# Local attention as (P x)(Wv Wo): normalised on GpSimd, turned by VectorE in square blocks, feed-forward one slot later

## The chip, the cores and the metric

The kernel runs on one core of one Trainium2 chip. The metric is device time in microseconds (us) from start to end of the program; lower is better. The figure shown for a kernel is the median of its runs; one more execution was taken with the hardware profiler, and all rows below are from that one.

## What is computed

`x` is 4 sequences of 512 tokens of width 128. First comes one causal attention layer with a learned position bias (stage A, which the change leaves alone), then 6 layers, each a local attention followed by a gated feed-forward network (FFN). Cut to what the change touches:

```python
def local_attention(q, k, v):            # 16 heads of 64, windows of 32 tokens
    bk2, bv2 = look(bk), look(bv)        # each window sees itself and the one before it
    sim = einsum('bhwie,bhwje->bhwij', bq, bk2) * 8.0
    attn = softmax(where(mask, -max, sim))
    return einsum('bhwij,bhwje->bhwie', attn, bv2)

def attn_layer(x, Wqkv, qs, ksc, Wo):
    q, k, v = split(x @ Wqkv)            # q, k: unit length, scaled, rotated
    return local_attention(q, k, v) @ Wo

for i in range(6):
    x = attn_layer(shift_tokens(x), ...) + x
    x = ffn_layer(shift_tokens(x), ...) + x   # layer norm, W1, a * gelu(gate), W2
```

## The kernel before, in words

Stage A takes the first fifth of the time. Stage B does the 6 layers. Its unit is a tile of 128 tokens. A batch is 4 tiles (one sequence) in one layer, so there are 24 batches, numbered i, of tiles t = 0 to 3; g = 4i + t numbers the 96 tiles. `pipeline` calls, on each engine apart, a function `slot(i, t)` for every tile in order and then for 8 more, and everything that the engine does stands in that function in a fixed order written by hand. Each engine works through its own list strictly in order, and waits on semaphores that other engines raise. In slot g the engines work on several tiles at once: `lagged(i, t, n)` is the tile n slots earlier, `live` says whether it exists.

A tile runs through the slots like this (lines of the kernel before):

- Slot g: TensorE projects q and k in four pieces j = 0 to 3 of 512 columns (`project`, L1070) into two alternating banks. ScalarE squares each piece (`square`, L1292), VectorE multiplies each by the cosine and the sine table (`rotate`, L1408; it waits until the piece is squared), GpSimd adds the two products (`add`, L1558). VectorE then sums the squares (`sum_squares`, L1417) and takes inverse roots in 12 small dependent steps (`inverse_norms`, ending at L183); GpSimd then multiplies q and k by them (`normalize`, L1567).
- Slot g+1: TensorE turns the four pieces (`turn_qk`, L1084), ScalarE copies them out.
- Slot g+2: mask and scores (L1133, L1144) into two banks; VectorE takes the row maxima off (`shift`, L1463 and L1465, once per bank); ScalarE does the exponentials. TensorE projects v (`project_v`, L1123), ScalarE copies it, and `move_v` lays it out by windows with 8 or 10 DMAs from SyncE's queue.
- Slot g+3: VectorE takes row sums and reciprocals (L1473, L1475). TensorE turns P (`turn_p`, 8 transposes), ScalarE copies it, TensorE multiplies by v (`product`, 64 small products, L1161), VectorE scales the result by the reciprocals at the end of the slot (`normalize_o`, L1483, two instructions).
- Slot g+4: TensorE turns the result (`turn_o`), ScalarE copies it, TensorE multiplies by Wo (`project_o`, L1173), VectorE adds it to y (`add_attention`, L1491).

The FFN of a batch follows two batches later: layer norm at t = 0 (statistics on VectorE; the scaling, L1347, at the end of ScalarE's slot), the three chunks of the hidden layer (`expand`, L1193, then gelu on ScalarE, L1340, then `gate` on VectorE, L1499) in t = 1 to 3, and `contract` (L1202) with `add_ffn` at the end of t = 3. ScalarE loads a function table twice per chunk (L1362), as gelu and exp don't share one.

On TensorE `project` of pieces 2 and 3 waits for the rotation that frees its bank, and between piece j and piece j+1 stands `turn_qk` of piece j of the tile before, which waits for GpSimd's `normalize`:

```python
                    if fed:
                        project(i, t, j)
...
                    if live(i, t, 1):
                        turn_qk(*lagged(i, t, 1), j)
```

Of the kernel before, what the change touches and what calls it, by code (L numbers as in the profile page):

```python
# [65 lines left out]
def window_masks():  # L66

    i = np.arange(P)[:, None] % WIN
    j = np.arange(2 * WIN)[None, :]
    inner = (j >= i) & (j <= i + WIN)  # L70
    first = inner & ((np.arange(P)[:, None] >= WIN) | (j >= WIN))
    return np.where(np.stack([inner, first], 1), 0.0, NEG).astype(mybir.dt.np(BF16))


def build(nc, a, out):

    ctx = ExitStack()
    with ctx:
# [9 lines left out]
        masks = keep("masks", [P, 2, 2 * WIN], BF16)  # L88
# [100 lines left out]
LN_STEPS = 4  # L189
# [760 lines left out]
def stage_b(nc, ctx, banks, a, out, x, ident, identb, masks, y, W, WF, tab, tab_base):  # L950

# [3 lines left out]
    def sem(name):  # L960
# [42 lines left out]
    rot, ssqd, newt, mxd, subd, sumd, invd, onorm, resid, lnc, gtd, yd = (
        sem(n) for n in ("rot_products", "sums_of_squares", "rsqrt_steps", "row_max", "scores_shifted",
                         "row_sums", "inverse_sums", "o_normed", "attn_added", "ln_steps", "gated", "ffn_added"))

    cleared, added, normd, ycd, tabs = (
        sem(n) for n in ("cleared", "rot_added", "qk_normed", "y_copied", "tables"))
    vp_ld = [sem("vp_loaded_even"), sem("vp_loaded_odd")]
    xs_ld, wa_ld, wf_ld, next_ld = (sem(n) for n in ("xs_loaded", "attn_weights", "ffn_weights", "next_ffn_weights"))  # L1010
# [672 lines left out]
```

## Time and profile before

| | |
|---|---|
| median of 3 runs | 2200.41 us (2199.84 to 2203.24) |
| the profiled execution, its own time | 2204.84 us |
| its span, first to last instruction | 2203.1 us |
| mean granted TensorE clock | 0.979 of full |
| busy: TensorE 2024.7, VectorE 1806.2, ScalarE 1412.3, GpSimd 1096.8 us | 92, 82, 64, 50 % |

A row of the time line is: start in us, duration in us, engine, line, operation, output and inputs with shapes, how many instructions; in brackets the time that the engine sat idle before it and who ended the wait. PE is TensorE, DVE VectorE, ACT ScalarE, POOL GpSimd. The clock was below full only while stage A starts and in the last slices of the span. Matmul ends are modelled, so that a busy TensorE need not be one at its peak. The start-to-start distance of two rows is what an instruction occupies its engine for; a duration also holds the latency at its end.

### The profile page before, as it was taken

How to read it: one execution, taken by the hardware profiler on the slowest of the kernel's cores; microseconds unless marked ns; L12 is line 12 of the kernel's file. 1: busy time of each engine (PE TensorE's matmuls, PEld its weight loads, DVE VectorE, ACT ScalarE, POOL GpSimd, SP SyncE). 2: the span in 40 equal slices, each digit the busy share in tenths (PEclk: the TensorE clock that was granted, in tenths of full speed). 3: DMA queues.
4: the chain of work that ended last, by engine and by line, in shares of the span. 5: the costliest groups of instructions: out<-in, count | busy, mean ns of one | idle time of the engine just before them, and what ended most of it. 6: DMA issues, size and time to landing. Idle time of an engine off the chain costs nothing. (4 is left out here: it accounts for less than half of the span.)

```text
span 2203.1 us, 81865 instructions
## 1 busy us (share of the span) xinstructions
PE 2024.7 (92%) x33762; PEld 1350.7 (61%) x33762; DVE 1806.2 (82%) x4122; ACT 1412.3 (64%) x2941; POOL 1096.8 (50%) x1163
## 2 busy tenths in 40 slices
PE   5899998589999999999999999999999999999984
PEld 4555655356666666666666666666666666666662
DVE  4667776698888888888988888888988888898862
ACT  3766675255776667666766676666766676667663
POOL 0555554365555555555555555555555555555520
PEclk8999999799999999999999999999999999999997
DMA  4100000023222223322232222322223222222220
GB/s 131 60 1 1 1 1 1 1 57 100 75 75 64 63 61 108 74 62 62 58 114 73 68 62 66 109 70 70 59 65 111 61 68 65 62 73 62 67 74 24
DMA packets 116056, 136.80 MB, mean 62 GB/s; under 512 B 50388, under 2 KB 63064, under 8 KB 114920
## 3 DMA queue, kind: packets, MB, share of 16 engines
q1 hardware_dynamic: 113080, 129.31, 22.1%
q8 instruction: 270, 4.42, 0.9%
q10 hardware_dynamic: 2608, 2.26, 0.3%
q14 instruction: 98, 0.80, 0.1%
HBM read 23.87 MB, written 1.09 MB: 11 GB/s over the span
## 5 line engine op out<-in xcount | busy, mean ns | idle before, releaser
L1567 POOL TENSOR_TENSOR b_qk<-b_qk,b_rn 128x512 f32<-128x512 f32 x384 | 388.7, 1045 | 552.4 <-DVE b_rn L183 552.4
L1558 POOL TENSOR_TENSOR b_qk<-b_rot 128x512 f32<-128x512 f32 x384 | 487.0, 1277 | 243.1 <-DVE b_rot L1408 242.9
L1408 DVE TENSOR_TENSOR b_rot<-bank,tab 128x1024 f32<-128x1024 f32 x384 | 462.8, 1221 | 140.1 <-ACT b_sq L1292 136.5
L1070 PE MATMUL bank<-W,b_xT 128*128 128x512 f32 x768 | 411.3, 618 | 8.5 <-DVE b_rot L1408 7.1
L1292 ACT ACTIVATE b_sq<-bank 128x512 f32<-128x512 f32 x384 | 230.2, 600 | 224.2 <-PE bank L1070 222.5
L1084 PEld LDWEIGHTS bank<-ident,b_qk 128*128 128x128 f32 x1536 | 187.0, 142 | 170.9 <-issue 152.3
L1084 PE MATMUL bank<-ident,b_qk 128*128 128x128 f32 x1536 | 236.6, 277 | 9.3 <-POOL b_qk L1567 8.7
L641 POOL TENSOR_TENSOR pr<-pr,rinv 128x128 f32<-128x128 f32 (+3 forms) x256 | 175.0, 723 | 139.6 <-DVE rinv L864 139.6
L1417 DVE TENSOR_REDUCE b_ssq<-b_sq 128x16 f32<-128x1024 f32 x192 | 224.2, 1208 | 0.0
L1123 PE MATMUL bank<-W,b_xT 128*128 128x512 f32 x384 | 211.9, 634 | 12.5 <-DVE b_rot L1408 12.4
L1321 ACT ACTIVATE b_v<-bank 128x512 f32<-128x512 f32 x192 | 114.8, 598 | 152.2 <-PE bank L1123 152.2
L1144 PEld LDWEIGHTS bank<-b_kT,b_qT 64*32 64x32 f32 x12288 | 135.7, 105 | 119.9 <-issue 119.8
L1173 PE MATMUL bank<-W,b_oT 128*128 128x128 f32 x1536 | 207.0, 281 | 0.9 <-ACT b_oT L1327 0.9
L1173 PEld LDWEIGHTS bank<-W,b_oT 128*128 128x128 f32 x1536 | 185.9, 191 | 11.4 <-ACT b_oT L1327 1.1
L1362 ACT ACT_TABLE_LOAD x144 | 184.8, 1283 | 2.6
L796 ACT ACTIVATE pr<-pr,negm 128x256 f32<-128x256 f32 (+3 forms) x256 | 140.3, 551 | 66.4 <-DVE negm L840 66.4
L1161 PE MATMUL bank<-b_vp,b_pT 64*32 64x64 f32 x12288 | 167.4, 224 | 16.8 <-DVE b_gT L1499 13.6
L1144 PE MATMUL bank<-b_kT,b_qT 64*32 64x64 f32 x12288 | 167.6, 224 | 6.7 <-issue 6.7
L840 DVE CUSTOM_DVE_ANT_0 pr<-bank,bias,nsn 128x256 f32<-128x256 f32 (+3 forms) x256 | 125.5, 546 | 55.6 <-PE bank L677 55.6
L1161 PEld LDWEIGHTS bank<-b_vp,b_pT 64*32 64x32 f32 x12288 | 134.3, 105 | 56.3 <-DVE b_gT L1499 29.3
L1070 PEld LDWEIGHTS bank<-W,b_xT 128*128 128x128 f32 x768 | 122.1, 192 | 59.8 <-issue 33.3
L1193 PE MATMUL bank<-b_hT,WF 128*128 128x512 f32 (+1 forms) x288 | 142.6, 619 | 16.5 <-ACT b_hT L1355 12.5
(162 smaller groups left out, 3426.0 us busy)
## 6 DMA issues: line engine op xcount, KB each, us to landing
b_vp<-b_v SPq DMA_DIRECT2D x576, 128.0 KB
b_vp<-b_v SPq DMA_DIRECT2D x336, 64.0 KB
W<-in_L_ffn_Wqkv SPq DMA_DIRECT2D x6, 1536.0 KB, 8.1
bias<-bias_rows SPq DMA_DIRECT2D x4, 1024.0 KB, 9.6
W<-in_L_ffn_Wo SPq DMA_DIRECT2D x6, 512.0 KB, 7.9
b_xs<-y SPq DMA_DIRECT2D x24, 128.0 KB
b_xs<-y SPq DMA_DIRECT2D x24, 127.0 KB
WF<-b_next_WF SPq DMA_DIRECT2D x5, 537.0 KB, 4.0
```

The costliest lines, as they stand in the source:

```text
L1070: pe.matmul(PJ[j % 2][:, :], xT[:, t * P:(t + 1) * P], cols(W, i, WSZ, O_QKV + 512 * j, 512), start=True, stop=True).then_inc(qk_mm, 1)
L1084: last = pe.transpose(TR[j % 2][:, q * P:(q + 1) * P], qk[:, t % 2, j, q * P:(q + 1) * P], ident[:, :])
L1123: pe.matmul(PJ[j][:, :].rearrange("p (q d) -> p q d", d=DH), xT[:, t * P:(t + 1) * P], w[:, j], start=True, stop=True).then_inc(v_mm, 1)
L1144: last = pe.matmul(SC[e][rows, q * 2 * WIN:(q + 1) * 2 * WIN], qT[half, t % 2, q, rows], kT[half, q, at:at + 2 * WIN], start=False, stop=True,
L1161: last = pe.matmul(OB[e][rows, q * DH:(q + 1) * DH], pT[half, q, rows], vp[half, t % 2, w, q * DH:(q + 1) * DH], start=True, stop=True)
L1173: last = pe.matmul(TR[1][:, 0:P], oT[:, q, :], w[:, q * P:(q + 1) * P], start=q == 0, stop=q == PAIRS - 1)
L1292: act.activation(sq[:, j, :], PJ[j % 2][:, :], ACT.Square).then_inc(sq_ev, 1)
L1362: act.activation(one[:, 1 + kind:2 + kind], one[:, 0:1], ACT.Exp if kind else ACT.Gelu).then_inc(tables_in, 1)
L1408: dve.tensor_tensor(rot2[:, j % 2, :, :].rearrange("p k (h d) -> p k h d", d=DH), PJ[j % 2][:, :].rearrange("p (h d) -> p h d", d=DH).unsq ...
L1417: dve.tensor_reduce(ssq[:, t % 2, HEADS * part:HEADS * (part + 1)], sq[:, 2 * part:2 * part + 2, :].rearrange("p j (h d) -> p (j h) d", d=DH),
L1558: pool.tensor_tensor(halves(qk[:, t % 2, j, :]), halves(rot2[:, j % 2, 0, :]), halves(rot2[:, j % 2, 1, :])[:, :, ::-1, :], ALU.add).then_ ...
L1567: pool.tensor_tensor(half, half, scale, ALU.mult).then_inc(normd, 1)
```

## The change

- The v projection, `move_v` with its DMAs, `turn_p` on TensorE, `product`, `turn_o`, `normalize_o` and `project_o` go. Since P(xWv)Wo = (Px)(Wv Wo) head by head, TensorE multiplies P by the tile itself (`mix`: 8 products of 32 rows by 512 columns, four row groups of the array, into banks 0 to 3, those of `project` and `turn_qk`); ScalarE copies the four results (`copy_z`, at the start of the next slot); `attend` multiplies by the folded matrices (16 products of 128 columns, into one of the FFN's two banks).
- The tile by windows comes from `turn_windows` (2 transposes) and `copy_windows`.
- The folded matrices of a layer are made ahead in 4 pieces (`turn_values`, `copy_values`, `fold_values`, `copy_folded`): for the first layer in batch 0, for the others at t = 1 of the four batches of the layer before (batches 1 to 20).
- P is scaled by GpSimd before it is used (`normalize_p`, one 128 x 1024 instruction, after `copy_y` and ahead of `add`), and turned by VectorE in 32 x 32 blocks (`turn_p`, one 128 x 1024 instruction, ahead of `sum_squares`).
- The row sums become one instruction. `rot2` has four buffers instead of two. The mask is put in by 8 products of 32 rows.
- FFN: statistics at t = 0 as before; the scaling on ScalarE at t = 1 between pieces 1 and 2; `turn_xn` at t = 2; the chunks at t = 2, t = 3 and t = 0 of the next batch, their table loads and gelu inside the slot's row of squares; `contract` at t = 1 after piece 1, `add_ffn` at t = 1 ahead of `turn_p`. The FFN weights alternate between two tensors. The pipeline has 4 slots more. `expand_after` puts the first chunk behind piece 2 and the others behind piece 1.

```diff
@@ TensorE @@
+            def mix(i, t):
+
+                g = NT * i + t
+                if live(i, t, -3):
+                    pe.wait_ge(rot, 4 * (g + 3) + 4)
+                if live(i, t, -2):
+                    pe.wait_ge(tr_ev, 4 * (g + 2) + 4)
+                pe.wait_ge(xw_ev, g + 1)
+                pe.wait_ge(ptd, g + 1)
+                for back in range(2):
                     for w in range(NWIN):
                         rows = slice(WIN * w, WIN * w + WIN)
+                        last = pe.matmul(Z[w][:, :].rearrange("p (h n) -> p h n", h=HEADS), xw[rows, t, back, :],
+                                         pT[rows, :, 1 - back, :], start=back == 0, stop=back == 1)
+                last.then_inc(z_mm, 1)
...
+            def attend(i, t, f, fold):
...
+                wait(pe, z_ev, NWIN * (g + 1))
+                wait(pe, resid, g)
...
+                if f:
+                    pe.wait_ge(ge_ev, 3 * f[0] + f[1] + 1)
...
             def slot(i, t):
                 g = NT * i + t
+                f, fold = ffn_at(i, t), fold_at(i, t)
                 for j in range(4):
...
                     if live(i, t, 1):
                         turn_qk(*lagged(i, t, 1), j)
+                    if t == 1 and j == 1 and live(i - 3):
+                        contract(i - 3, g)
+                    if f and j == expand_after(f[1]):
+                        expand(*f, g)
+                    if fold and j == 1:
+                        turn_values(*fold, g)
+                    if fold and j == 2:
+                        fold_values(*fold)
                 if live(i, t, 4):
+                    attend(*lagged(i, t, 4), f, fold)
+                if f:
+                    pe.wait_ge(gtd, 3 * f[0] + f[1] + 1)
+                if t == 1:
+                    wait(pe, yd, i - 2)
+                if live(i):
+                    wait(pe, xw_ev, g)
+                    if live(i, t, -1):
+                        turn_x(*lagged(i, t, -1))
+                    turn_windows(i, t)
                 if live(i, t, 3):
+                    mix(*lagged(i, t, 3))
@@ ScalarE @@
             def slot(i, t):
+                f, fold = ffn_at(i, t), fold_at(i, t)
+                if live(i, t, 4):
+                    copy_z(*lagged(i, t, 4))
                 for j in range(4):
+                    if fold and j == 3:
+                        copy_folded(*fold)
                     if live(i):
                         square(i, t, j)
-                    if j == 0 and live(i - 2) and t == 1:
+                    if t == 2 and j == 0 and live(i - 2):
                         copy_xn(i - 2)
                     if live(i, t, 1):
                         copy_qk(*lagged(i, t, 1), j)
...
+                    if fold and j == 1:
+                        copy_values(*fold)
+                    if t == 1 and j == 1 and live(i - 2):
+                        layernorm(i - 2)
+                    if f and j == expand_after(f[1]):
+                        load_table(3 * f[0] + f[1], 0)
+                    if f and j == expand_after(f[1]) + 1:
+                        gelu(*f)
+                if f:
+                    load_table(3 * f[0] + f[1], 1)
                 if live(i, t, 2):
                     for e in range(2):
                         exponentials(*lagged(i, t, 2), e)
@@ VectorE @@
+            def turn_p(i, t):
+
+                g = NT * i + t
+                dve.wait_ge(pnd, g + 1)
+                wait(dve, z_mm, g)
+                dve.transpose(pT[:, :, :, :].rearrange("p h b n -> p (h b n)"),
+                              pr[:, t % 2, :, :, :].rearrange("p q e k -> p (q e k)")).then_inc(ptd, 1)
...
-                if live(i, t, 3):
-                    normalize_o(*lagged(i, t, 3))
@@ GpSimd @@
+            def normalize_p(i, t):
+                pool.wait_ge(invd, NT * i + t + 1)
+                p = pr[:, t % 2, :, :, :].rearrange("p q e k -> p (q e) k")
+                pool.tensor_tensor(p, p, rinv[:, :].unsqueeze(2).broadcast_to([P, HEADS, 2 * WIN]),
+                                   ALU.mult).then_inc(pnd, 1)
```

**VectorE at the end of a slot and the start of the next.** Before, with the statistics done, the order was this (L1483 `normalize_o`, L1491 `add_attention`, L1473 and L1475 row sums and reciprocals, L1408 `rotate`):

```order
L183 SCALAR_TENSOR_TENSOR b_rn<-b_nt,b_rn 128x32
L1483 TENSOR_TENSOR b_o<-bank,b_rinv 128x8x64 x2
L1491 TENSOR_TENSOR y<-bank,y 128x128
L1473 TENSOR_REDUCE b_rsum<-b_pr 128x8 x2
L1475 RECIPROCAL b_rinv<-b_rsum 128x16
L1408 TENSOR_TENSOR b_rot<-bank,tab 128x1024 x2
```

Now (L1486 is `add_ffn`, L1465 the turning of P, L1398 the sums of squares, L184 the last step of the inverse roots, L1472 `add_attention`, L1389 `rotate`):

```order
L1486 TENSOR_TENSOR y<-bank,y 128x512
L1465 STREAM_TRANSPOSE b_pT<-b_pr 128x1024
L1398 TENSOR_REDUCE b_ssq<-b_sq 128x16 x2
...
L184 SCALAR_TENSOR_TENSOR b_rn<-b_nt,b_rn 128x32
L1472 TENSOR_TENSOR y<-bank,y 128x128
L1454 TENSOR_REDUCE b_rsum<-b_pr 128x16
L1458 RECIPROCAL b_rinv<-b_rsum 128x16
L1389 TENSOR_TENSOR b_rot<-bank,tab 128x1024 x2
```

The two instructions of `normalize_o` no longer stand between the inverse roots and the rotations; the turning of P stands ahead of the sums of squares.

**TensorE at t = 1 of a batch**, pieces 1 and 2 of the projection (L1078) with `turn_qk` (L1089), now:

```order
L1078 MATMUL bank<-W,b_xT 128x512
L1089 MATMUL bank<-ident,b_qk 128x128 x4
L1202 MATMUL bank<-b_WF_odd,b_gT 128x128 x12
L1160 MATMUL bank<-ident,W 128x128 x2
L1078 MATMUL bank<-W,b_xT 128x512
L1089 MATMUL bank<-ident,b_qk 128x128 x4
L1169 MATMUL bank<-W,b_wvT 128x128 x4
L1078 MATMUL bank<-W,b_xT 128x512
```

Before, `contract` (L1202) stood at the end of t = 3, behind all four pieces; now it stands, with the first half of a fold piece (L1160), between pieces 1 and 2.

**ScalarE in the same slot**, now (L1272 `square`, L1285 `copy_qk`, L1328 `copy_values`, L1311 the scaling of the layer norm):

```order
L1291 ACTIVATE b_zT<-bank 128x16x32 x4
L1272 ACTIVATE b_sq<-bank 128x512
L1285 ACTIVATE b_qT<-bank 128x512
L1272 ACTIVATE b_sq<-bank 128x512
L1285 ACTIVATE b_qT<-bank 128x512
L1328 ACTIVATE b_wvT<-bank 64x2x128 x2
L1311 ACTIVATE b_xn<-b_xs,b_nmean,b_rn 128x128 x4
L1272 ACTIVATE b_sq<-bank 128x512
L1285 ACTIVATE b_kT<-bank 128x4x128
L1335 ACTIVATE b_vo<-bank 128x512
```

Before, the four instructions of the scaling stood at the end of the slot t = 0, behind the exponentials; now they stand, behind `copy_values`, ahead of the square of piece 2.

## Rows read from the trace of the kernel before

**Rows 1.** The page: busy time, share of the span and instructions by engine.

```profile
PE 2024.7 (92%) x33762; PEld 1350.7 (61%) x33762; DVE 1806.2 (82%) x4122; ACT 1412.3 (64%) x2941; POOL 1096.8 (50%) x1163
```

**Rows 2.** Windows: 1000 to 1500 us; length, busy by engine, clock granted, DMA share, GB/s.

```profile
1000.00:1500.00 500.00, 481.65 (x9143) 326.54 (x9144) 442.31 (x875) 338.21 (x640) 266.12 (x259) 1.00 0.28 75
```

**Rows 3.** Time line, DVE, one slot (t = 2).

```profile
1000.10 1.27 DVE L1473 TENSOR_REDUCE b_rsum<-b_pr 128x8 f32<-128x512 f32 x2
...
1002.13 2.35 DVE L1408 TENSOR_TENSOR b_rot<-bank,tab 128x1024 f32<-128x1024 f32 x2 [0.48 <-ACT b_sq L1292]
...
1005.12 0.69 DVE L1465 TENSOR_TENSOR b_pr<-bank,b_mx 128x512 f32<-128x512 f32 x1
1005.90 1.22 DVE L1408 TENSOR_TENSOR b_rot<-bank,tab 128x1024 f32<-128x1024 f32 x1
1007.45 1.22 DVE L1408 TENSOR_TENSOR b_rot<-bank,tab 128x1024 f32<-128x1024 f32 x1 [0.33 <-ACT b_sq L1292]
1008.59 0.74 DVE L1499 SCALAR_TENSOR_TENSOR b_gT<-bank,WF,b_gel 128x512 f32<-128x512 f32 x1
...
1010.57 2.33 DVE L1417 TENSOR_REDUCE b_ssq<-b_sq 128x16 f32<-128x1024 f32 x2
...
1015.62 1.29 DVE L1483 TENSOR_TENSOR b_o<-bank,b_rinv 128x512 f32<-128x512 f32 x2
1016.83 0.28 DVE L1491 TENSOR_TENSOR y<-bank,y 128x128 f32<-128x128 f32 x1
1017.03 1.27 DVE L1473 TENSOR_REDUCE b_rsum<-b_pr 128x8 f32<-128x512 f32 x2
```

**Rows 4.** Time line, DVE: reciprocals of slots 4, 8, 12, 84, 96; last attention add.

```profile
469.48 0.25 DVE L1475 RECIPROCAL b_rinv<-b_rsum 128x16 f32<-128x16 f32 x1
...
532.77 0.25 DVE L1475 RECIPROCAL b_rinv<-b_rsum 128x16 f32<-128x16 f32 x1
...
606.14 0.25 DVE L1475 RECIPROCAL b_rinv<-b_rsum 128x16 f32<-128x16 f32 x1
...
1898.76 0.25 DVE L1475 RECIPROCAL b_rinv<-b_rsum 128x16 f32<-128x16 f32 x1
...
2113.53 0.25 DVE L1475 RECIPROCAL b_rinv<-b_rsum 128x16 f32<-128x16 f32 x1
...
2160.09 0.29 DVE L1491 TENSOR_TENSOR y<-bank,y 128x128 f32<-128x128 f32 x1 [2.33 <-PE bank L1173]
```

**Rows 5.** The page, DVE: one sum of squares over 1024 elements.

```profile
L1417 DVE TENSOR_REDUCE b_ssq<-b_sq 128x16 f32<-128x1024 f32 x192 | 224.2, 1208 | 0.0
```

**Rows 6.** Time line, POOL, across the end of a slot.

```profile
1015.67 4.05 POOL L1567 TENSOR_TENSOR b_qk<-b_qk,b_rn 128x512 f32<-128x512 f32 x4 [5.63 <-DVE b_rn L183]
1020.66 2.51 POOL L1558 TENSOR_TENSOR b_qk<-b_rot 128x512 f32<-128x512 f32 x2 [0.71 <-DVE b_rot L1408]
```

**Rows 7.** Time line, PE: turn and project, a chunk, contract.

```profile
1017.93 0.66 PE L1084 MATMUL bank<-ident,b_qk 128*128 128x128 f32 x4
1018.42 1.02 PE L1070 MATMUL bank<-W,b_xT 128*128 128x512 f32 x2
...
1019.72 1.88 PE L1193 MATMUL bank<-b_hT,WF 128*85 128x512 f32 x4
...
1031.68 2.86 PE L1202 MATMUL bank<-WF,b_gT 128*128 128x128 f32 x24
```

**Rows 8.** Groups by line and form, ACT, 400 to 2150 us: busy, mean ns.

```profile
L1292 ACT ACTIVATE b_sq<-bank 128x512 f32<-128x512 f32 x384 | 230.2, 600 | 224.2 <-PE bank L1070 222.5
```

**Rows 9.** Time line, ACT: the layer norm's scaling, and gelu.

```profile
1052.70 1.65 ACT L1347 ACTIVATE b_xn<-b_xs,b_nmean,b_rn 128x128 f32<-128x128 f32 x4 [1.07 <-DVE b_nmean L1439]
...
1061.23 0.69 ACT L1340 ACTIVATE b_gel<-bank,WF 128x512 f32<-128x512 f32 x1
```

**Rows 10.** Groups by line and form, POOL, stage A: a row scaled by its sum.

```profile
L641 POOL TENSOR_TENSOR pr<-pr,rinv 128x512 f32<-128x512 f32 x56 | 58.5, 1044 | 0.0
```

**Rows 11.** Time line, PE, stage A: products that use half the array's rows each.

```profile
289.55 1.77 PE L677 MATMUL bank<-kT_a,qT_a 64*128 64x512 f32 x8
```

More of the change, by code:

```diff
@@ L188 @@
 RN_STEPS = 1 + RSQRT_STEPS
-LN_STEPS = 4
+LN_STEPS = 3
 NORM_STEPS = 3 + RSQRT_STEPS + 1
@@ L1003, in stage_b @@
[L1003 to L1010, printed above, removed]
+    qk_mm, tr_mm, s_mm, z_mm, wo_mm, xn_mm, ga_mm, y2_mm, xt_mm, xw_mm, fw_mm, fm_mm = (
+        sem(n + "_filled") for n in ("qk", "qkT", "scores", "mixed", "attended", "xnT", "ffn", "y2", "xT", "windows",
+                                     "wvT", "vo"))
@@ L1157, in product @@
                     for w in range(NWIN):
                         rows = slice(WIN * w, WIN * w + WIN)
-                        for e in range(2):
-                            half = slice(DH * e, DH * e + DH)
-                            last = pe.matmul(OB[e][rows, q * DH:(q + 1) * DH], pT[half, q, rows],
-                                             vp[half, t % 2, w, q * DH:(q + 1) * DH], start=True, stop=True)
-                if pairs[-1] == PAIRS - 1:
-                    last.then_inc(o_mm, 1)
@@ new lines, in mix @@
+                last.then_inc(z_mm, 1)
+            def attend(i, t, f, fold):
+                g = NT * i + t
+                wait(pe, z_ev, NWIN * (g + 1))
+                wait(pe, resid, g)
+                if i % NB == 0 and t == 0:
+                    pe.wait_ge(vo_ev, NB * (i // NB + 1))
+                if f:
+                    pe.wait_ge(ge_ev, 3 * f[0] + f[1] + 1)
+                if fold:
+                    pe.wait_ge(vo_ev, NB * fold[0] + fold[1] + 1)
+                for h in range(HEADS):
+                    last = pe.matmul(OB[0][:, 0:P], zT[:, h, :], vo[:, (i // NB) % 2, h, :], start=h == 0,
+                                     stop=h == HEADS - 1)
+                last.then_inc(wo_mm, 1)
@@ new lines, in turn_values, with fold_values @@
+            def turn_values(layer, piece, g):
+                n = NB * layer + piece
+                wait(pe, wa_ld, attn_ready(layer))
+                wait(pe, resid, g - 4)
+                wait(pe, vo_ev, n)
+                for k in range(2):
+                    c = O_QKV + 2 * INNER + (2 * piece + k) * P
+                    last = pe.transpose(OB[0][:, k * P:(k + 1) * P], cols(W, NB * layer, WSZ, c, P), ident[:, :])
+                last.then_inc(fw_mm, 1)
+            def fold_values(layer, piece):
+                pe.wait_ge(fw_ev, NB * layer + piece + 1)
+                for k in range(2):
+                    wo = cols(W, NB * layer, WSZ, O_WO + (2 * piece + k) * P, P)
+                    for e in range(2):
+                        last = pe.matmul(OB[0][:, (2 * k + e) * P:(2 * k + e + 1) * P], wvT[:, k, e, :], wo,
+                                         start=True, stop=True)
+                last.then_inc(fm_mm, 1)
```

441 lines of the change are left out of this document (167 added, 274 removed).

## The prediction, as it was put on record

> **What bounds the kernel now.** I read the page first: TensorE is busy 92% of the span, VectorE 82% [rows 1]. That names TensorE, but its ends are modelled, so I went on to a stretch in the middle, where the clock is granted in full and VectorE is busy 442 of 500 us, 88% [rows 2], and then to VectorE's time line. In a slot (t = 2) it runs nearly without a gap from one row-sum to the next, 1000.10 to 1017.03, 16.93 us [rows 3]; the named waits are 0.48 and 0.33 us, both for a square on ScalarE. Start to start: row sums and reciprocal end in rotations of 1.14 us each (1007.45 to 1008.59), a gate, two pairs of maximum and subtraction, then 5.05 us of sums of squares and inverse roots (1010.57 to 1015.62), 1.21 us of `normalize_o` (1015.62 to 1016.83), 0.20 of the attention add. Taking the named waits and 0.28 us of small gaps off, the slot holds 15.84 us of VectorE work. So VectorE's own list sets the pace, and every stall on it counts. Slots 12 to 84, 18 batches, take 1898.76 - 606.14 = 1292.62 us, **71.81 a batch** [rows 4]; by the same reading of its four slots a batch is 65.0 us of VectorE work and 6.8 of waits.
>
> **What the change takes off and puts on VectorE.** Off: `normalize_o`, 1.21 us a slot, and one instruction's overhead of the row sums, 0.05. On: the turning of P, 128 x 1024. The trace has no such instruction. Bounds: at one element per cycle it lasts what other rows of 1024 last, 1.21 to 1.22 us [rows 3, 5], some 1.13 start to start; at two elements per cycle what rows of 512 last, 0.69 to 0.74 [rows 3], some 0.65 start to start; at half the pace 2.2. I take 1.13, as every 4-byte row of this trace goes at one pace (1024 in 1.2, 512 in 0.7). Net a slot: -1.21 - 0.05 + 1.13 = -0.13, a batch 65.0 - 0.5 = **64.5**. The work therefore hardly falls; the waits decide.
>
> **What it does to the waits.** Let N be the end of the inverse roots (1015.62 [rows 3]).
>
> Every slot. Piece 1's rotation hangs on a chain: GpSimd's first `normalize` ends at N+1.12 (four in 4.05 from N+0.05 [rows 6]); `turn_qk` of piece 0 starts at 1.18 and holds TensorE for 0.49 (1017.93 to 1018.42 [rows 7]); `project` of piece 1 takes 1.02 [rows 7], its result is there at 2.69; the square takes 0.60 [rows 8], so the rotation can start at 3.37. Before, VectorE spent 1.21 of that on `normalize_o`, and came to this rotation after it could start. Now add, row sums, reciprocal and rotation 0 are over at 2.80: it waits 0.57. This is the cover that the change takes away: nearly half of what `normalize_o` gives back.
>
> t = 2: chunk 0 stands ahead of `project` of piece 3 and of its square; rotation 3 can start at 7.68 where VectorE is ready at 6.97: 0.71. The chunk's 1.88 us [rows 7] on TensorE is what does it.
>
> t = 0 and t = 3: a chunk now stands ahead of `project` of piece 2: result at 5.7, square until 6.34, VectorE ready at 5.83: 0.55. Then gelu, 0.6 [rows 9], goes ahead of square 3: rotation 3 waits 0.41.
>
> t = 1, batches 1 to 20: `contract`, 2.7 us of TensorE [rows 7], runs from 2.97 to 5.67, two transposes of a fold until 5.89; on ScalarE `copy_values` 6.1 to 6.66, then the layer norm's scaling, 1.65 [rows 9], until 8.33; only then square 2, until 8.93. Rotation 2, ready at 5.83, waits **3.1 us**, rotation 3 another 0.33. Without a fold (batches 21 to 23) it is 1.7.
>
> Sum of a batch: 64.5 + 4 x 0.57 + 0.71 + 2 x 0.96 + 3.5 = 72.9. The old waits mostly go: the table loads no longer stand ahead of square 0 (the 0.48 of [rows 3]), and `contract` not at the end of t = 3. Some 0.1 of jitter is left: **73.0**, 1.2 more than 71.81, over 18 batches **+22**.
>
> **What hides the rest.** `normalize_p`: two halves at 1.04 [rows 10] are 2.1 at most; GpSimd idles 5.63 us a slot for the inverse roots [rows 6], and needs P turned only some 3 us later. Without that cover (moved to VectorE) it would cost what a row of 1024 costs, 1.1 a slot. The Trainium skill ("GPSIMD Engine Reference", the introduction and section 4.1) calls this engine the wrong one for plain elementwise work, VectorE being about twice as fast. The trace puts the difference at 2.1 against 1.2 [rows 5, 10], so the rule holds; but moving it by that rule would add 1.1 us to each slot of the bounding engine, some 100 us in all, for time that is idle now. `mix`: 16 half-speed passes of 512 columns would be some 7 us one after another; passes on half of the array's rows overlap two by two [rows 11] (eight in 1.77 us, 0.22 each, where a full pass takes 0.51 [rows 7]). With four row groups I take 1.8 us, from N-4.85 on, when P is turned. Four copies on ScalarE, each at most the 0.60 of the square [rows 8], then end early enough for square 0 with 1.6 us to spare, 0.6 after t = 2. `attend`'s 32 passes cost TensorE no more than the products, turns and 16 passes that go. The DMAs of `move_v` end no named wait of VectorE's slot [rows 3], and the queues are busy 28% [rows 2]: nothing for them.
>
> **The edges**, from the same walk. Batch 2 takes 606.14 - 532.77 = 73.4 before, with the first FFN in it; now it has no chunk until t = 2 and lacks the last: -4. Batch 1, 63.3 [rows 4], -1 (its fold wait replaces work). Batches 21 to 23, without folds: -2.3. Ramp, no v projection or `move_v` in the first slots: -3. Drain: the last attention add stands at 2160.09, 46.6 us after the reciprocal of slot 96 [rows 4]; with `turn_p`, `turn_o` and their copies gone from the chain I get some 41: -5.4, with the last FFN's chain behind it as before. Together -15.7; as each is an estimate, between -5 and -25.
>
> **Sum.** 22 - 16 = +6 on the profiled execution's 2204.84 (span 2203.1): 2211. The median of the runs lies 4.4 below that execution, so **2207 us**. About 92 slots run at the pace, so 0.1 us a slot is 9 us: the walk is good to perhaps 0.4 a slot, 37 us, either way.
>
> **Rivals.**
> - *P is turned faster* (two elements per cycle): 0.5 less in 92 slots, -46, **2161**. Against it: no row of this trace has two 4-byte elements a cycle. The break-even against the median is near 1.06 us for the turn. Chance 0.14. The Trainium skill ("Vector Engine (DVE) Microarchitecture Reference", section 3.8) has the 32 x 32 transposition pipelined at one element per cycle per lane; no run here shows it yet, and by that rule this case would fall away.
> - *The waits overlap or are shorter than I walked*, t = 1 above all: if ScalarE's scaling ran beside TensorE's `contract` and not after `copy_values`, rotation 2 would wait 1.7 as in a slot without a fold: 1.4 x 20 = -28, **2179**. For it: layer norm needs nothing of TensorE; against: its place in ScalarE's list, behind `copy_values`. Part of the forecast's own spread.
> - *P is turned at half the pace* (reading across 32-element blocks): +1.1 in 92 slots, +100, **2307**, slower. The change is slower by over 0.2% from a turn of some 1.11 us on. Against: nothing; no row shows a transposition on VectorE. Chance 0.11.
> - *The row groups overlap only by two*: `mix` takes 3.5 and not 1.8; copies end 1.7 later, beyond the slack of 1.6 and 0.6 to spare, and push square 0 and what follows: some 4.7 a batch, with the scores after t = 2, +100, **2307**. For it: the trace shows two, not four [rows 11]. Chance 0.08; with all one after another, +240 and more, 0.02.
> - *The clock falls* to 1.2 GHz, since small products leave TensorE less busy: against it, the clock is full through 500 us at mixed work [rows 2]. Every chain above grows by a microsecond or more a slot: I put it at **2300** or more. Chance 0.03.
>
> **How the numbers follow.** Forecast and its spread 0.62, faster turn 0.14, slower turn 0.11, slower mix 0.10, clock 0.03. Changes of 0.2%, 4.4 us, are about the least that a measurement of this kernel tells from none. Within the forecast's case (2207, mostly 2170 to 2244, with the overlap rival as its fast end) I put two fifths below 2196, an eighth between 2196 and 2205, the rest above: faster 0.62 x 0.40 + 0.14 = 0.39; same 0.62 x 0.13 = 0.08; slower 0.62 x 0.47 + 0.24 = 0.53. The range goes from below the fast turn to just beyond the two slow rivals, 2150 to 2310; it leaves out the worse half of the slow cases, 0.12, and the fast cases' ends, some 0.06. The likeliest case alone has 2170 to 2244.
>
> **What would show it.** Right: the turn of P near 1.2 us on VectorE, the batch period near 73, a wait for a square of about 0.6 before rotation 1 in each slot and of about 3 before rotation 2 at t = 1, with the layer norm's scaling ahead of that square on ScalarE; GpSimd's scaling of P near 2 us and nobody waiting for it; the clock full. Wrong: a turn far from 1.2; VectorE waiting before rotation 0 or for P's scaling; `mix` over 2 us; a granted clock below full in the middle; or a batch whose waits differ from 8.4 us by more than 2.

## The result, and the profile after

The changed kernel takes 2235.88 us (median; 2235.25 to 2235.96), against 2201.51 before in the same comparison: ratio 1.0155, 95% interval 1.0138 to 1.0173, slower by 1.5%. The forecast was 2207, slower by 0.3%, with a range of 2150 to 2310. So the sign was right and the time lies in the range, but the forecast put the loss at 6 us where it is 34. The profiled execution after is 2235.88 us long with a span of 2234.1; the spans differ by 31.0.

The page after, busy time by engine (the row of [rows 1]):

```profile
PE 1920.7 (86%) x23634; PEld 1283.4 (57%) x23634; DVE 1784.4 (80%) x3929; ACT 1400.2 (63%) x2917; POOL 1265.6 (57%) x1260
```

Every engine but GpSimd has less to do, VectorE 22 us less, TensorE 104 less, and the kernel is slower: what grew is waiting. Reciprocals of slots 4, 12, 84 and 96 on VectorE's time line, as in [rows 4]:

```profile
471.40 0.25 DVE L1458 RECIPROCAL b_rinv<-b_rsum 128x16 f32<-128x16 f32 x1
...
605.02 0.25 DVE L1458 RECIPROCAL b_rinv<-b_rsum 128x16 f32<-128x16 f32 x1
...
1933.50 0.25 DVE L1458 RECIPROCAL b_rinv<-b_rsum 128x16 f32<-128x16 f32 x1
...
2149.09 0.25 DVE L1458 RECIPROCAL b_rinv<-b_rsum 128x16 f32<-128x16 f32 x1
```

They split the 31.0 us: up to slot 4 +1.9, slots 4 to 12 -3.0, slots 12 to 84 **+35.9** (1328.48 against 1292.62), slots 84 to 96 +0.8, the drain -4.5. So the loss is made in the steady state, 18 batches at 73.8 in place of 71.81. Within a batch it is made at t = 1: from reciprocal to reciprocal the slots t = 0 to 3 took 18.77, 18.03, 17.03 and 17.98 us on average before and take 18.82, 20.80, 16.96 and 17.22 now. The slot t = 3, which `contract` has left, gives 0.76 back.

VectorE's time line at t = 1 of batch 9 (compare the slot of [rows 3]):

```profile
1067.19 0.25 DVE L1458 RECIPROCAL b_rinv<-b_rsum 128x16 f32<-128x16 f32 x1
1067.36 1.16 DVE L1389 TENSOR_TENSOR b_rot<-bank,tab 128x1024 f32<-128x1024 f32 x1
1069.01 1.23 DVE L1389 TENSOR_TENSOR b_rot<-bank,tab 128x1024 f32<-128x1024 f32 x1 [0.49 <-ACT b_sq L1272]
...
1074.82 1.23 DVE L1389 TENSOR_TENSOR b_rot<-bank,tab 128x1024 f32<-128x1024 f32 x1 [3.26 <-ACT b_sq L1272]
1076.29 1.23 DVE L1389 TENSOR_TENSOR b_rot<-bank,tab 128x1024 f32<-128x1024 f32 x1 [0.24 <-ACT b_sq L1272]
...
1079.35 1.24 DVE L1465 STREAM_TRANSPOSE b_pT<-b_pr 128x1024 f32<-128x1024 f32 x1
```

Three rotations wait for a square: 0.49, 3.26 and 0.24 us; the turning of P waits for nothing. ScalarE just before the long wait ends:

```profile
1071.72 0.77 ACT L1328 ACTIVATE b_wvT<-bank 64x256 f32<-64x256 f32 x2 [2.25 <-PE bank L1160]
1072.52 1.65 ACT L1311 ACTIVATE b_xn<-b_xs,b_nmean,b_rn 128x128 f32<-128x128 f32 x4
1074.19 0.60 ACT L1272 ACTIVATE b_sq<-bank 128x512 f32<-128x512 f32 x1
```

This is the predicted chain: the fold's copy waits 2.25 us for TensorE, the layer norm's scaling follows it, square 2 follows that, and rotation 2 starts 0.03 us after the square has ended.

The slots of the steady batches, from reciprocal to reciprocal: t = 0 18.82, t = 2 16.96, t = 3 17.22, the same in all 18 batches to 0.08. But t = 1 comes in two lengths, 19.79 as in batch 9 in 7 of the 18 batches, and **21.45** in the other 11. Windows over the first 4 us of t = 1 in batches 3 to 10 show what goes with it (columns as in [rows 2]; the clock is the third number from the end), and, in the last two rows, the idle time of TensorE just before t = 1 of batches 9 and 10:

```profile
623.85:627.85 4.00, 4.00 (x19) 3.36 (x18) 3.32 (x5) 1.79 (x3) 4.00 (x5) 0.61 0.01 2
698.27:702.27 4.00, 4.00 (x33) 3.47 (x31) 3.48 (x5) 1.68 (x3) 4.00 (x5) 1.00 0.00 0
771.06:775.06 4.00, 4.00 (x18) 3.01 (x17) 2.92 (x4) 1.79 (x3) 4.00 (x5) 0.57 0.01 4
845.50:849.50 4.00, 4.00 (x32) 3.47 (x31) 3.47 (x5) 1.68 (x3) 4.00 (x5) 1.00 0.02 4
918.30:922.30 4.00, 4.00 (x18) 2.86 (x17) 2.46 (x3) 1.80 (x3) 4.00 (x5) 0.58 0.02 4
992.76:996.76 4.00, 4.00 (x18) 3.13 (x17) 3.09 (x4) 1.79 (x3) 4.00 (x5) 0.57 0.00 0
1067.19:1071.19 4.00, 4.00 (x33) 3.47 (x31) 3.47 (x5) 1.68 (x3) 4.00 (x5) 1.00 0.00 0
1139.99:1143.99 4.00, 4.00 (x18) 2.86 (x17) 2.63 (x4) 1.79 (x3) 4.00 (x5) 0.57 0.01 4
1064.27:1066.86 2.59, 0.00 (x1) 0.04 (x1) 2.37 (x9) 0.00 (x0) 1.15 (x2) 1.00 0.00 0
1137.08:1139.66 2.58, 0.00 (x1) 0.04 (x1) 2.37 (x9) 0.00 (x0) 1.15 (x2) 1.00 0.00 0
```

Batches 4, 6 and 9, at 1.00, are the ones with 19.8; batches 3, 5, 7, 8 and 10, at 0.57 to 0.61 and 18 or 19 matmuls where 32 or 33 went through, have 21.4. In all 18 batches the two go together without exception. TensorE's time line at the same place of batch 9 and of batch 10:

```profile
1066.86 0.63 PE L1089 MATMUL bank<-ident,b_qk 128*128 128x128 f32 x4 [2.59 <-issue]
1067.32 1.02 PE L1078 MATMUL bank<-W,b_xT 128*128 128x512 f32 x2
1068.18 0.60 PE L1089 MATMUL bank<-ident,b_qk 128*128 128x128 f32 x4
1068.62 2.84 PE L1202 MATMUL bank<-b_WF_odd,b_gT 128*128 128x128 f32 x24
...
1139.66 0.66 PE L1089 MATMUL bank<-ident,b_qk 128*128 128x128 f32 x4 [2.58 <-issue]
1140.12 1.90 PE L1078 MATMUL bank<-W,b_xT 128*128 128x512 f32 x2
1141.82 1.06 PE L1089 MATMUL bank<-ident,b_qk 128*128 128x128 f32 x4
1142.67 3.26 PE L1202 MATMUL bank<-b_WF_odd,b_gT 128*128 128x128 f32 x24
```

Piece 1's projection takes 1.02 us in the one and 1.90 in the other, the turn 0.60 and 1.06, contract 2.84 and 3.26: TensorE runs at 1.2 GHz instead of 2.4 for some 3.4 us (0.57 of full over 4 us), after 2.6 us in which it had nothing to do. The idle time is the same in both batches, and the clock fell in only one of them. The Trainium skill ("TensorE: Matmul & The Clock Gate", Part 1) has TensorE drop to half its clock when it has been idle and come back when it is busy; the rows agree with both halves of that.

The kernel before had less idle time at this place, here in batch 9, where TensorE turned the layer norm's tile ahead of the turn of piece 0:

```profile
1054.50 0.63 PE L1182 MATMUL bank<-ident,b_xn 128*128 128x128 f32 x4 [0.68 <-ACT b_xn L1347]
```

Its clock fell at t = 1 of batch 2 alone (0.83 of full from 548 to 558 us). It was also below full from 340 to 500 us (0.91, 0.82 and 0.92 in three windows), which the remark on the clock under the profile before leaves out.

### The profile page after: what moved, and what is told of

Read it like the earlier page. It is cut to its first block and busy times, and to the rows that moved or that the text cites. A ratio compares the mean times of both kernels' runs of the same rounds, so it can differ in the third digit from the quotient of the medians.

```text
span 2234.1 us, 60088 instructions
## 1 busy us (share of the span) xinstructions
PE 1920.7 (86%) x23634; PEld 1283.4 (57%) x23634; DVE 1784.4 (80%) x3929; ACT 1400.2 (63%) x2917; POOL 1265.6 (57%) x1260
## 5 line engine op out<-in xcount | busy, mean ns | idle before, releaser
L1389 DVE TENSOR_TENSOR b_rot<-bank,tab 128x1024 f32<-128x1024 f32 x384 | 463.9, 1209 | 208.4 <-ACT b_sq L1272 207.9
L1538 POOL TENSOR_TENSOR b_qk<-b_rot 128x512 f32<-128x512 f32 x384 | 479.8, 1276 | 70.1 <-DVE b_rot L1389 70.0
L1078 PE MATMUL bank<-W,b_xT 128*128 128x512 f32 x768 | 418.1, 627 | 2.4 <-ACT b_xT L1258 1.5
L1148 PE MATMUL bank<-b_vo,b_zT 128*128 128x128 f32 x3072 | 365.0, 277 | 53.6 <-ACT b_gel L1303 35.2
L1148 PEld LDWEIGHTS bank<-b_vo,b_zT 128*128 128x128 f32 x3072 | 350.2, 192 | 73.6 <-issue 73.6
L1089 PEld LDWEIGHTS bank<-ident,b_qk 128*128 128x128 f32 x1536 | 191.0, 145 | 285.2 <-issue 266.7
L1089 PE MATMUL bank<-ident,b_qk 128*128 128x128 f32 x1536 | 242.2, 282 | 110.1 <-issue 93.7
L1291 ACT ACTIVATE b_zT<-bank 128x512 f32<-128x512 f32 x384 | 198.3, 602 | 153.0 <-PE bank L1132 153.0
L1272 ACT ACTIVATE b_sq<-bank 128x512 f32<-128x512 f32 x384 | 229.9, 599 | 96.5 <-PE bank L1078 85.7
L1132 PE MATMUL bank<-b_pT,b_xw 32*128 32x512 f32 x1536 | 193.7, 617 | 51.2 <-DVE b_pT L1465 51.1
L1285 ACT ACTIVATE b_qT<-bank 128x512 f32<-128x512 f32 x192 | 114.4, 596 | 171.8 <-PE bank L1089 171.8
L1398 DVE TENSOR_REDUCE b_ssq<-b_sq 128x16 f32<-128x1024 f32 x192 | 221.1, 1191 | 0.0
L1552 POOL TENSOR_TENSOR b_pr<-b_pr,b_rinv 128x1024 f32<-128x1024 f32 x96 | 182.7, 1903 | 15.9 <-DVE b_rinv L1458 15.9
L1297 ACT ACTIVATE b_pr<-b_pr 128x512 f32<-128x512 f32 x192 | 118.1, 626 | 53.8 <-DVE b_pr L1447 49.8
L1078 PEld LDWEIGHTS bank<-W,b_xT 128*128 128x128 f32 x768 | 123.7, 195 | 45.7 <-issue 33.0
```

What stands on the lines that cost most here:

```text
L1078: pe.matmul(PJ[j % 2][:, :], xT[:, WIN + t * P:WIN + (t + 1) * P], cols(W, i, WSZ, O_QKV + 512 * j, 512), start=True, stop=True).then_inc( ...
L1089: last = pe.transpose(TR[j % 2][:, q * P:(q + 1) * P], qk[:, t % 2, j, q * P:(q + 1) * P], ident[:, :])
L1132: last = pe.matmul(Z[w][:, :].rearrange("p (h n) -> p h n", h=HEADS), xw[rows, t, back, :], pT[rows, :, 1 - back, :], start=back == 0, sto ...
L1148: last = pe.matmul(OB[0][:, 0:P], zT[:, h, :], vo[:, (i // NB) % 2, h, :], start=h == 0, stop=h == HEADS - 1)
L1272: act.activation(sq[:, j, :], PJ[j % 2][:, :], ACT.Square).then_inc(sq_ev, 1)
L1291: act.activation(zT[:, :, WIN * w:WIN * w + WIN], Z[w][:, :].rearrange("p (h n) -> p h n", h=HEADS), ACT.Copy).then_inc(z_ev, 1)
```

## The experiments

All are edits of the changed kernel. Where the time of the kernel before differs between comparisons (2201 to 2206), ratios to it and profiled spans are compared: the changed kernel has 1.0155 and 2234.1.

**e4: TensorE kept busy.** Two copies of piece 1's projection before the first turn of t = 1, into the bank that the real one then overwrites.

```diff
+                    if t == 1 and j == 0 and live(i) and live(i, t, 1):
+                        keep_busy(i, t)
                     if live(i, t, 1):
                         turn_qk(*lagged(i, t, 1), j)
...
+            def keep_busy(i, t):
+
+                g = NT * i + t
+                wait(pe, rot, 4 * g)
+                wait(pe, z_ev, NWIN * (g - 4) + 2)
+                for _ in range(2):
+                    pe.matmul(PJ[1][:, :], xT[:, WIN + t * P:WIN + (t + 1) * P],
+                              cols(W, i, WSZ, O_QKV + 512, 512), start=True, stop=True)
```

> Two extra copies of piece 1's projection are put into TensorE's idle 2.6 us ahead of the first turn of t = 1 (their result is overwritten by the real one). Theory that the long t = 1 slots (21.45 against 19.79 us) are TensorE at the lower clock after that idle time: the matmuls at t = 1 keep their full-clock length (piece 1 in 1.02 us, not 1.90), all t = 1 slots with a fold take 19.8, and the 13 falls give back 1.65 each, about -20: 2216. Rival (the long slots come from a transfer or another wait that coincides): 2236, long slots as often as before. If the extra work runs over the idle time, up to 0.5 in each of 24 slots, +12 on either.

Measured: 2212.21 us, ratio 1.0030 (1.0016 to 1.0044), span 2210.7, 23.4 less. TensorE's time line in front of t = 1 of batch 10, L1087 being the extra work:

```profile
1129.95 1.98 PE L1087 MATMUL bank<-W,b_xT 128*128 128x512 f32 x4
1132.60 0.63 PE L1098 MATMUL bank<-ident,b_qk 128*128 128x128 f32 x4 [0.67 <-issue]
1133.06 1.02 PE L1078 MATMUL bank<-W,b_xT 128*128 128x512 f32 x2
```

0.67 us of idle time is left of 2.6, and the projection takes 1.02. The windows over the first 4 us of t = 1 in batches 3 and 5, slow in the changed kernel, and 10:

```profile
623.49:627.49 4.00, 4.00 (x33) 3.47 (x32) 3.48 (x5) 1.68 (x3) 4.00 (x5) 1.00 0.01 2
...
769.05:773.05 4.00, 4.00 (x33) 3.47 (x32) 3.48 (x5) 1.68 (x3) 4.00 (x5) 1.00 0.01 4
...
1132.94:1136.94 4.00, 4.00 (x33) 3.47 (x32) 3.48 (x5) 1.68 (x3) 4.00 (x5) 1.00 0.00 0
```

Every steady batch now takes 72.74 to 72.81, and t = 1 is 19.78 in each. So the long slots come from the clock, and from nothing that coincides with it: work that nobody uses makes the kernel 1% faster. 72.78 is also the batch that the prediction worked out without a fall, 73.0, to 0.2.

**e1: the layer norm's scaling behind piece 3.**

```diff
-                    if t == 1 and j == 1 and live(i - 2):
-                        layernorm(i - 2)
...
+                if t == 1 and live(i - 2):
+                    layernorm(i - 2)
                 if f:
                     load_table(3 * f[0] + f[1], 1)
```

> The layer norm's scaling on ScalarE moves from between pieces 1 and 2 of t = 1 to behind piece 3; nothing else moves. My theory (the chain contract, copy of the fold, scaling, square 2 is one after another): square 2 then follows its projection at once, rotation 2 starts about 1.6 us earlier in 19 slots (batches 2 to 20), -31 us against the changed kernel's 2236, so about 2205, and the wait before rotation 2 at t = 1 falls from 3.3 to about 1.6. Rival (the scaling runs beside contract and costs nothing there): 2236, the wait unchanged.

Measured: 2217.53 us, ratio 1.0050 (1.0031 to 1.0069), span 2216.2, 17.9 less: little over half of what was expected, and 4.7 of it stands ahead of slot 4, which the edit does not touch; the 18 steady batches give 11.8. In batches without a fall the wait before rotation 2 at t = 1 goes from 3.26 to 1.65, as expected, but rotation 3, behind the fold's products on TensorE, now waits 0.97 where it waited 0.24: part of the wait moved on by one piece, and t = 1 shortens by 0.9 only (18.90 against 19.79). And the clock fell in 15 of the 18 steady batches, not in 11; why it fell more often is not shown. The rival, that the scaling costs nothing there, is out all the same.

**e2: contract behind piece 3.**

```diff
-                    if t == 1 and j == 1 and live(i - 3):
-                        contract(i - 3, g)
...
+                if t == 1 and live(i - 3):
+                    contract(i - 3, g)
                 if live(i, t, 4):
                     attend(*lagged(i, t, 4), f, fold)
```

> contract moves from between pieces 1 and 2 of t = 1 to behind piece 3 on TensorE; the scaling stays. My theory: the scaling then ends some 2.2 us earlier too, as the fold's copies no longer wait for contract; rotation 2 waits about 1.0 instead of 3.3 us, 18 slots of -2.2 and 3 of -1.3, -43; where the clock has fallen, contract no longer runs slowly in the chain, up to -8 more: 2185 to 2193. Rival (contract's 2.7 us only move: the feed-forward add and the attended product behind it come late, and the next slot starts late): 2225 or more, with a new wait before the feed-forward add.

Measured: 2194.65 us, just above the range expected, ratio 0.9951 (0.9934 to 0.9967), span 2197.7, 36.4 less (this execution is 4.8 above the median of its kernel). The wait before rotation 2 at t = 1 is 1.12 on average in the steady batches, where 1.0 was expected. t = 2 has grown by 0.4: rotation 1 waits 0.9 there, where it waited 0.56. The clock falls at t = 1 in 16 of the 18 steady batches; the two others take 70.6, with 17.41 at t = 1 and 17.12 at t = 2.

**e3: both moves.** The diffs of e1 and e2 together.

> Both moves of e1 and e2 together: at t = 1 the layer norm's scaling and contract stand behind piece 3. Theory (the wait before rotation 2 at t = 1 is this chain and nothing else): the wait goes to 0 to 0.2, so 1.1 us in 21 slots below e2's 2195: 2172. TensorE's list at t = 1 is then the longest of all (some 17 us with contract and a fold), so that part may come back as a wait before rotation 1 of t = 2, up to 0.5 in each: 2172 to 2182. Rival (square 2 waits for something else): 2190 or more, as e2.

Measured: 2191.89 us, ratio 0.9937 (0.9920 to 0.9953), span 2189.8. The wait before rotation 2 at t = 1 is 0 in every steady batch, so the chain was all of it. But the time is hardly below e2's. Five steady batches take 70.6, as e2's two without a fall do; in the other thirteen the clock falls at t = 1, and they take 71.9 to 72.2. In all 18, fall or not, t = 2 has 18.14, with rotation 1 waiting as here in batch 9, which has no fall:

```profile
1072.31 1.22 DVE L1389 TENSOR_TENSOR b_rot<-bank,tab 128x1024 f32<-128x1024 f32 x1 [1.45 <-ACT b_sq L1272]
```

TensorE works without a gap from the end of t = 1 to this projection and comes late. Against e2's batches without a fall, t = 1 gains 1.0 (16.39) and t = 2 gives 1.0 back: once `contract` is out of the way, the move of the scaling buys nothing in such a batch.

**e9: both moves, TensorE kept busy.** The diffs of e3 and e4 together.

> e3 with the two extra copies of piece 1's projection of e4 ahead of the first turn of t = 1. Theory (what e3 lacked of its expected time is the lower clock at t = 1, seen there in 13 batches, with t = 1 and t = 2 together at 36.1 us instead of 34.5): no slow matmuls from batch 2 on, every batch at 70.6, 13 times some 1.5 less than e3's 2192: 2172. Rival (with contract behind piece 3, TensorE's list itself is late at the start of t = 2, whatever the clock): 2190, batches of 72 as before.

Measured: 2166.97 us, ratio 0.9830 (0.9812 to 0.9849), span 2164.5, 25.3 below e3. Every steady batch takes 70.51 to 70.64. What e3 lacked of its expected time was the clock; the 1.45 us before rotation 1 of t = 2 are still there, so that part is TensorE's longer list at t = 1 and not the clock.

**e5: piece 1 ahead of the turn of piece 0.**

```diff
                 for j in range(4):
...
-                    if live(i):
+                    if live(i) and j != 1:
                         project(i, t, j)
                     if live(i, t, 2) and j == 0:
                         scores(*lagged(i, t, 2), (4, 5, 6, 7))
+                    if live(i) and j == 0:
+                        project(i, t, 1)
...
-                    if live(i):
+                    if live(i) and j != 1:
                         square(i, t, j)
+                    if live(i) and j == 0:
+                        square(i, t, 1)
```

> On TensorE the projection of piece 1 moves ahead of the turn of piece 0, and on ScalarE its square ahead of that turn's copy. Theory (piece 1 hangs on GpSimd's first normalize only through TensorE's order): the wait before rotation 1 (0.56 us in every slot) goes; what stands behind it still hangs on the second normalize, so the slot shortens by less, 0.57 at t = 2, 0.4 at t = 0 and 3, 0.35 at t = 1, 1.7 a batch, 23 batches, -40; TensorE is idle for 1.0 us less before t = 1, so that the clock may stay, up to -20 more: 2176 to 2196. Rival (the wait only moves to rotation 2, which hangs on the chain anyway): 2230 to 2236.

Measured: 2195.55 us, ratio 0.9950 (0.9935 to 0.9966), span 2193.8, 40.3 less. VectorE's time line at t = 2 of batch 9:

```profile
1071.95 2.29 DVE L1393 TENSOR_TENSOR b_rot<-bank,tab 128x1024 f32<-128x1024 f32 x2
...
1075.48 1.21 DVE L1393 TENSOR_TENSOR b_rot<-bank,tab 128x1024 f32<-128x1024 f32 x1
1077.97 1.23 DVE L1393 TENSOR_TENSOR b_rot<-bank,tab 128x1024 f32<-128x1024 f32 x1 [1.28 <-ACT b_sq L1274]
```

Rotations 0 and 1 run as a pair: the wait before rotation 1 is gone in every slot. Part of it moves on: at t = 0 and t = 3 rotation 2 waits 0.8 where it waited 0.46. At t = 2 the slot stays at 16.95, since rotation 3 now waits 1.28 in place of 0.63: it hangs on the chunk on TensorE and didn't move, against the 0.57 that I had expected there. t = 0 and t = 3 gain 0.29, t = 1 0.28. That is 0.86 a batch, 20 us in all. The rest is the clock, which fell at t = 1 of 3 batches instead of 14, 11 times some 1.6, 18 us: a microsecond of real work in the idle time, which leaves 1.5 us of it, does most of what the extra work of e4 does.

**e6: P scaled on VectorE.**

```diff
                 dve.reciprocal(rinv[:, :], rsum[:, :]).then_inc(invd, 1)
+                dve.wait_ge(invd, g + 1)
+                p = pr[:, t % 2, :, :, :].rearrange("p q e k -> p (q e) k")
+                dve.tensor_tensor(p, p, rinv[:, :].unsqueeze(2).broadcast_to([P, HEADS, 2 * WIN]),
+                                  ALU.mult).then_inc(pnd, 1)
...
-                if live(i, t, 3):
-                    normalize_p(*lagged(i, t, 3))
```

> The scaling of P moves from GpSimd to VectorE, behind the reciprocal and ahead of rotation 0, 1.1 to 1.2 us in each of 96 slots. Theory A, my prediction's (VectorE's list is the bound, each microsecond on it counts): +100 to +110 on the changed kernel's 2236, so about 2340. Theory B (VectorE now waits for squares whose times hang on the end of the inverse roots and on TensorE's order; work put ahead of rotation 1 falls into these waits): rotation 1 no longer waits, rotations 2 and 3 start where they did, except at t = 0 and 3 some 0.3 later: 0 to 0.3 a slot, 2236 to 2260.

Measured: 2266.87 us, ratio 1.0273 (1.0256 to 1.0291), span 2265.2, 31.1 more. Neither theory has the number. VectorE's time line at t = 2:

```profile
1100.76 1.43 DVE L1461 TENSOR_TENSOR b_pr<-b_pr,b_rinv 128x1024 f32<-128x1024 f32 x1
1102.12 2.34 DVE L1389 TENSOR_TENSOR b_rot<-bank,tab 128x1024 f32<-128x1024 f32 x2
...
1108.18 1.23 DVE L1389 TENSOR_TENSOR b_rot<-bank,tab 128x1024 f32<-128x1024 f32 x1 [1.27 <-ACT b_sq L1272]
```

TensorE's piece 2 in the same slot:

```profile
1103.38 1.13 PE L1078 MATMUL bank<-W,b_xT 128*128 128x512 f32 x2 [1.25 <-DVE b_rot L1389]
```

At t = 0 and t = 3 the slot is as long as before (18.83, 17.21): 1.36 us of new work cost nothing, as theory B says, and t = 1 is not longer either (19.78 without a fall). At t = 2 it costs 1.51, all of it and more: there the chunk stands behind piece 2, piece 2's bank is freed by rotation 0, and so the late rotation 0 pushes piece 2, the chunk, piece 3 and rotation 3 one after another. That is what B left out: 1.51 in 23 batches is 35, and two falls of the clock fewer (9 of the 18 steady batches) take some 3 off. Theory A, that each microsecond on VectorE counts, is out by 70 us.

**e7: three moves.** The diffs of e3 and e5 together.

> e3 and e5 together: piece 1 ahead of the turn of piece 0, contract and the scaling behind piece 3. Theory (the waits are separate and add): t = 0, 2 and 3 as in e5 (18.54, 16.95, 16.94), t = 1 from 19.5 to between 16.0 (VectorE's work) and 17.3 (TensorE's list): batches of 68.4 to 69.7 instead of 71.9, 2195 less 20 times 2.2 to 3.5: 2125 to 2150. Rival (TensorE's list at t = 1 is the bound and gives it back in t = 2): 2170 or more.

Measured: 2162.69 us, ratio 0.9806 (0.9780 to 0.9832), span 2161.4, 72.7 less. It lies between the two: t = 1 is 16.1 without a fall and up to 17.8 with one, but t = 2 goes up from 16.95 to 18.2, rotations 0, 1 and 3 waiting 0.15, 0.62 and 1.52 there, since TensorE is late from t = 1, as the rival says. The clock falls in 8 of the 18 steady batches; the others take 69.7 to 69.8.

**e8: the chunks behind piece 3 as well.** The diffs of e7, and:

```diff
-                    if f and j == expand_after(f[1]):
-                        expand(*f, g)
...
+                if f:
+                    expand(*f, g)
                 if t == 1 and live(i - 3):
                     contract(i - 3, g)
...
-                    if f and j == expand_after(f[1]):
-                        load_table(3 * f[0] + f[1], 0)
-                    if f and j == expand_after(f[1]) + 1:
-                        gelu(*f)
...
                 if f:
+                    load_table(3 * f[0] + f[1], 0)
+                    gelu(*f)
                     load_table(3 * f[0] + f[1], 1)
...
+                if live(i, t, 3):
+                    turn_p(*lagged(i, t, 3))
                 if f:
                     gate(*f)
                 if t == 1 and live(i - 3):
                     add_ffn(i - 3)
-                if live(i, t, 3):
-                    turn_p(*lagged(i, t, 3))
```

> e7, and the three chunks of the feed-forward network (product, table loads, gelu) behind piece 3 as well, with the gate and the feed-forward add behind the turning of P. Theory: rotations 2 and 3 wait for nothing at t = 0, 2 and 3 either (1.1 to 1.3 a slot in e5); a batch comes down to VectorE's 64.5 of work plus up to 2 of small waits, 65 to 67, some 3 below e7: 2060 to 2090. Rival (attend, which waits for gelu, comes later and with it TensorE's products by windows and the next slot's scores; TensorE, busy some 16 us a slot, becomes the bound): 2115 or more, with waits before rotation 0 or the first maximum.

Measured: 2101.97 us, ratio **0.9533** (0.9519 to 0.9547), 4.7% faster than the kernel before, span 2102.1, 132.0 less than the changed kernel. The window of [rows 2], for this kernel:

```profile
1000.00:1500.00 500.00, 470.86 (x6649) 315.04 (x6648) 460.74 (x882) 351.58 (x672) 330.47 (x302) 1.00 0.06 17
```

VectorE is busy 461 of 500 us (442 before the change) at the full clock; a steady batch takes 67.75. Rotations 2 and 3 wait for nothing, but for 0.46 at t = 1; rotation 1 waits 0.62 at t = 0, 2 and 3, and rotation 0 0.48 at t = 3 and 0.1 to 0.2 at t = 0 and 2. These squares come late because TensorE does, which has no gap in front of these projections, and together the waits take back 3.1 us a batch: part of the way to the rival, and 12 us above what I expected. The idle time before t = 1 is down to 0.4 us, and the clock does not fall in any steady batch, so that part of the gain is the clock's.

## Why the prediction was right or wrong, point by point

- **The turn of P at one element a cycle: right.** 1233 ns mean over the middle of the span, against 1.21 to 1.22 for other rows of 1024 [rows 3, 5]:

```profile
L1465 DVE STREAM_TRANSPOSE b_pT<-b_pr 128x1024 f32<-128x1024 f32 x78 | 96.2, 1233 | 0.0
```

  Both rivals on its pace are out. The rule that the prediction cites beside the fast one ("Vector Engine (DVE) Microarchitecture Reference", section 3.8, of the Trainium skill) agrees with it.
- **`mix` with four row groups at once: right.** 16 passes hold TensorE for 1.93 us where 1.8 was predicted, here the start of the one row to that of the next in TensorE's time line after:

```profile
1132.11 2.00 PE L1132 MATMUL bank<-b_pT,b_xw 32*128 32x512 f32 x16 [0.70 <-DVE b_pT L1465]
1134.04 0.41 PE L1103 MATMUL bank<-masks,identb 32*32 32x512 bf16 x8
```

  Rotation 0 waits in one of the 72 steady slots, 0.18 us, so nothing comes late behind it. The rival of two groups is out.
- **GpSimd's scaling of P hidden: right.** 1.90 us each, and the turn of P never waits (0.0 in the row above). **Its price without the cover: wrong.** "Some 100 us in all" counted each microsecond on VectorE in full; e6 measured 31, because in three slots of four VectorE had waits into which it falls. Nor does it take twice as long on GpSimd, as the prediction read from 2.1 against 1.2: the same instruction takes 1.90 us there and 1.41 on average on VectorE (e6).
- **The waits: right in place, and nearly in size.** Without a fall of the clock: before rotation 1, 0.49 to 0.56 (0.57 predicted); t = 2, rotation 3, 0.63 (0.71); t = 0 and 3, rotation 2 0.46 (0.55) and rotation 3 0.31 to 0.33 (0.41); t = 1, rotation 2 3.26 (3.1), without a fold 1.43 (1.7), and rotation 3 0.24 (0.33). Each named wait shrank or went when the named step was moved: the one at t = 1 by half (e1), by two thirds (e2) and wholly (e3), the one before rotation 1 in e5, those behind the chunks in e8. But part of what went came back further on in every run. Without a fall a batch is 72.8 where 73.0 was worked out; the waits are 7.9 of it and not 8.4, the rest 64.9 and not 64.6, so that two misses cancel in part.
- **The clock: wrong, and the step that failed.** The prediction let TensorE keep its full clock in the middle, since [rows 2] shows 1.00, and gave a fall 0.03, as something that would befall the whole kernel at 2300 us or more; "a granted clock below full in the middle" was its own sign of being wrong. In the middle the falls came in one place, at t = 1: with the statistics of the layer norm at the end of t = 0, VectorE's chain to the next turn is longest there, and the change has taken away products and turns that filled this time on TensorE (2.6 us idle; 1.0, 0.4 and 0.3 before the slots t = 0, 2 and 3). The clock fell there in 14 of batches 1 to 23: 11 of the 18 steady ones at 1.65, 18.2 us, and in batches 2, 21 and 22, 4.4 more. e4 gives 23.4 us back, of the 25 between the forecast's +6 and the 31.0 of the spans. That it then lands on the forecast (ratio 1.0030) is in part luck: the steady batches of e4 lose 17.3 us where 22 were worked out, and its edges gain 9.7 and not 16.
- **The edges: -16 predicted, -4.8 measured** (+1.9, -3.0, +0.8 and -4.5), the 4.4 of falls in batches 2, 21 and 22 among it. Up to slot 4 it was +1.9 and not -3. The first rotation of stage B starts between 405.4 and 412.8 us from kernel to kernel of this study, with stage A untouched, so the count has to start there: from that rotation to the reciprocal of slot 4 it is 57.9 us before and 61.2 after (60.4 to 61.3 in e1 to e4 and e9). The ramp lost some 3 us and gained nothing. The granted clock from 445 to 475 us is 1.00 before and 0.83 after; whether that is the cause was not tested. The drain gained 4.5 (5.4 predicted).
- **That VectorE's list sets the pace: not tested for the kernel before, half right for the changed one.** In e6 VectorE took 1.36 us more in each slot and only t = 2 grew. As far as the waits, e5 and e6 show, what sets the pace of the changed kernel is a loop: end of the inverse roots, GpSimd's multiplication, TensorE's turn, the projections behind it, square, rotation.

## What to carry to other kernels

When an edit takes work off the engine that sets the pace, look up what other engines did in that time: here a step of 1.21 us was also the cover of a chain of 3.4, and 0.56 of it came back as a wait. Place long optional work (chunks, folds, scalings) behind the last step that the pacing engine waits for within a slot, on every in-order queue alike; three such moves, and piece 1 ahead of the turn, turned 1.5% of loss into 4.7% of gain with the same instructions. Then look at the next slot: a list that is merely longer at its end gives the time back there, as TensorE's did in e3. And read the granted clock at the places where the change leaves TensorE idle, not as a mean over the middle.

## What the runs showed of the hardware

After 2.6 us of idle time TensorE's clock fell at t = 1 of 14 batches of the changed kernel and not of 7 others, with the same code and the same idle time; in batches 1 and 12 the idle time was 1.0 and 0.9 us, and it did not fall. What decides between them was not tested. A fall lasted some 3.4 us, and two extra projections of 1 us each, whose results nobody reads, kept it away at t = 1 of all 23 batches. 32 x 32 transposition on VectorE, 128 x 1024 at 4 bytes, took 1.23 us, within 2% of the 1.21 of an elementwise instruction of that size; four row groups of 32 on TensorE put 16 passes of 512 columns through in 1.93 us, where a projection on the whole array has two of them in 1.02.
